# Node-row statistics of a graph layer on ScalarE's accumulator instead of VectorE's batch-norm statistics

### Which function is being tuned?

```python
def _layernorm(x, axis=-1, eps=1e-05):
    m = jnp.mean(x, axis=axis, keepdims=True)
    v = jnp.var(x, axis=axis, keepdims=True)
    return (x - m) / jnp.sqrt(v + eps)
...
    edge_index = jnp.stack([src, dst])
    xn = _layernorm(x, axis=-1)
    x = x + _L0_gnn_ref(xn, edge_index, ...) + _L0_mix_ref(xn[None], ...)[0]
    x = x + _L0_ffn_ref(_layernorm(x, axis=-1)[None], ...)[0]
```

### What was edited?

VectorE's 50 `bn_stats` and the arithmetic on their results go. ScalarE sums each row with the accumulator output of a Copy, makes minus the mean, and sums the squared deviations with the accumulator output of a Square whose bias is minus the mean: two instructions a tile, each behind a wait for the last but one. For tiles 0 to 17 (EARLY = 18) it does so before the sort's blocks, once X is in. For tiles 18 to 49 it does so between the units: six of these instructions after each of the first units, until all 64 are done. VectorE makes the variances and the normalisers in two groups; the second group's steps stand in sort blocks 3 and 4. The inverse deviation is exp(-0.5 ln(var)) on ScalarE, refined by the same step as before, instead of a square root and a reciprocal. The bias rows move between `choose(1)` and `choose(2)`. ScalarE's copy of WT comes after the early statistics.

```diff
@@ -154,14 +154,16 @@
             tile2_at = a.at
             tile2 = a.take(128, JW, 2, dtype=F16)
             p = Arena(rest, tile2_at, a.at)
-            stats = p.take(R, T, 6)
-            mean, var, rstd, shift = p.take(R, T), p.take(R, T), p.take(R, T), p.take(R, T)
+            row_sum, less_mean, squares = p.take(R, T), p.take(R, T), p.take(R, T)
+            var, rstd, shift = p.take(R, T), p.take(R, T), p.take(R, T)
+            unused = p.take(R, D, dtype=BF16)
             ks_sum, mins = p.take(R, D), p.take(128, 4)
             edge_buf = a.take(128, SLOTS, 64, 2, dtype=I32)
             slot_buf = a.take(128, SLOTS, GC, dtype=I32)
             v2i, v2h = a.take(128, 64, dtype=I32), a.take(128, 64, dtype=I32)
             seg = a.take(128, GC, T + 1)
             seg_sum = a.take(128, GC)
+            unused2 = a.take(R, D, dtype=BF16)
             re_at = a.at
             re = a.take(R, 2, 2, D)
             row_part = Arena(rest, re_at, a.at).take(65, ROW_W, dtype=BF16)[:, 0:ROW_W]
@@ -231,8 +233,10 @@
             bv = b.take(1, D)
             HOT_FREE = -(-b.at // (BW * T // 2))
             LATE = UNITS[9][0]
-
-            weights_in, mix_made, ra = sem("weights_in"), sem("mix_made"), sem("dve_setup_step")
+            EARLY = UNITS[5][0]
+            SUMS_AT = (EARLY * 2 + 1, T * 2 + 2)
+
+            weights_in, mix_made, row_sums = sem("weights_in"), sem("mix_made"), sem("row_sums")
             scattered = [sem(f"scattered{u}") for u in range(SLOTS)]
             item_made, items_psum, items_copied = sem("item_made"), sem("items_psum"), sem("items_copied")
             prep_psum, WT_done, row_done, va_done = sem("prep_psum"), sem("WT_done"), sem("row_done"), sem("va_done")
@@ -566,11 +570,46 @@
                             act.dma_start(to, of).then_inc(weights_in, 16)
                     assert len(loads) == 12
 
+                    act.preload_act_table_set("natural_log_exp_and_others")
+                    made = [0]
+
+                    def counted_sum(ins):
+
+                        made[0] += 1
+                        ins.then_inc(row_sums, 1)
+
+                    def statistics(lo, hi):
+
+                        for t in range(lo, hi):
+                            act.wait_ge(row_sums, max(made[0] - 1, 0))
+                            counted_sum(act.activation((unused, unused2)[made[0] % 2], X[:, t, :], ACT.Copy,
+                                                       accum_out=row_sum[:, t:t + 1]))
+                            if t % 3 == 2:
+                                yield
+                        act.wait_ge(row_sums, made[0])
+                        counted_sum(act.activation(less_mean[:, lo:hi], row_sum[:, lo:hi], ACT.Copy, scale=-1.0 / D))
+                        act.wait_ge(row_sums, made[0])
+                        for t in range(lo, hi):
+                            act.wait_ge(row_sums, max(made[0] - 1, 0))
+                            counted_sum(act.activation((unused, unused2)[made[0] % 2], X[:, t, :], ACT.Square,
+                                                       bias=less_mean[:, t:t + 1], accum_out=squares[:, t:t + 1]))
+                            if t % 3 == 2:
+                                yield
+
+                    def inverse_deviations(g, lo, hi):
+
+                        act.wait_ge(stats_done, g + 1)
+                        act.activation(shift[:, lo:hi], var[:, lo:hi], ACT.Ln).then_inc(std_done, 1)
+                        act.wait_ge(std_done, 2 * g + 1)
+                        act.activation(rstd[:, lo:hi], shift[:, lo:hi], ACT.Exp, scale=-0.5).then_inc(std_done, 1)
+
+                    act.wait_ge(x_in, 32)
+                    act.wait_ge(hot_done, NB)
+                    for _ in statistics(0, EARLY):
+                        pass
+                    inverse_deviations(0, 0, EARLY)
                     act.wait_ge(prep_psum, 2)
                     act.copy(WT[:, :, 0:D], bank[0].rearrange("p (c n) -> p c n", c=DC)).then_inc(WT_done, 1)
-                    act.wait_ge(stats_done, 1)
-                    act.activation(rstd, var, ACT.Sqrt).then_inc(std_done, 1)
-                    act.preload_act_table_set("natural_log_exp_and_others")
 
                     def normalise(t):
 
@@ -608,12 +647,23 @@
                     act.wait_ge(norm_ready, 1)
                     act.wait_ge(slots_empty, 16)
                     normalise(0)
+                    later = statistics(EARLY, T)
                     for t in range(T):
                         turned(t)
+                        if t + 1 == EARLY:
+                            act.wait_ge(norm_ready, 2)
                         if t < T - 1:
                             normalise(t + 1)
                         key_parts(t)
                         table_rows(t)
+                        if t < EARLY - 4:
+                            for _ in range(2):
+                                next(later, None)
+                        if t == EARLY - 4:
+                            for _ in later:
+                                pass
+                            assert made[0] == SUMS_AT[1]
+                            inverse_deviations(1, EARLY, T)
 
                 @block.vector
                 def _(dve):
@@ -800,11 +850,6 @@
                         step(dve.tensor_reduce(scal[:, 0:1], in_use, AX, ALU.add))
                         step(dve.tensor_copy(rounds, scal[:, 0:1]))
 
-                    def statistics(lo, hi):
-
-                        for t in range(lo, hi):
-                            dve.bn_stats(stats[:, t, :], X[:, t, :]).then_inc(ra, 1)
-
                     def bias_rows():
 
                         m = [0]
@@ -833,32 +878,30 @@
                         part(dve.tensor_tensor(row3[64:65], brow[64:65], row_part[64:65], ALU.subtract))
                         assert m[0] == ROW_STEPS
 
-                    def normalisers():
-
-                        dve.wait_ge(ra, T)
-                        mo, me = stats[:, :, 4], stats[:, :, 1]
-                        step(dve.tensor_tensor(mean, me, mo, ALU.add))
-                        step(dve.tensor_tensor(shift, me, mo, ALU.subtract))
-                        step(dve.tensor_scalar(mean, mean, 0.5, None, ALU.mult))
-                        step(dve.tensor_tensor(shift, shift, shift, ALU.mult))
-                        step(dve.tensor_tensor(var, stats[:, :, 2], stats[:, :, 5], ALU.add))
-                        step(dve.tensor_scalar(var, var, 1.0 / D, LN_EPS, ALU.mult, ALU.add))
-                        dve.scalar_tensor_tensor(var, shift, 0.25, var, ALU.mult, ALU.add).then_inc(stats_done, 1)
-                        bias_rows()
-                        dve.wait_ge(std_done, 1)
-                        step(dve.reciprocal(rstd, rstd))
-                        step(dve.tensor_tensor(shift, rstd, rstd, ALU.mult))
-                        step(dve.tensor_tensor(shift, shift, var, ALU.mult))
-                        step(dve.tensor_scalar(shift, shift, -0.5, 1.5, ALU.mult, ALU.add))
-                        step(dve.tensor_tensor(rstd, rstd, shift, ALU.mult))
-                        dve.scalar_tensor_tensor(shift, mean, -1.0, rstd, ALU.mult, ALU.mult).then_inc(norm_ready, 1)
-
-                    dve.wait_ge(x_in, 32)
-                    statistics(0, T)
+                    def variances(g, lo, hi):
+
+                        dve.wait_ge(row_sums, SUMS_AT[g])
+                        dve.tensor_scalar(var[:, lo:hi], squares[:, lo:hi], 1.0 / D, LN_EPS, ALU.mult, ALU.add
+                                          ).then_inc(stats_done, 1)
+
+                    def normalisers(g, lo, hi):
+
+                        r, f = rstd[:, lo:hi], shift[:, lo:hi]
+                        dve.wait_ge(std_done, 2 * g + 2)
+                        step(dve.tensor_tensor(f, r, r, ALU.mult))
+                        step(dve.tensor_tensor(f, f, var[:, lo:hi], ALU.mult))
+                        step(dve.tensor_scalar(f, f, -0.5, 1.5, ALU.mult, ALU.add))
+                        step(dve.tensor_tensor(r, r, f, ALU.mult))
+                        dve.tensor_tensor(f, less_mean[:, lo:hi], r, ALU.mult).then_inc(norm_ready, 1)
+
                     item_flags()
-                    normalisers()
-                    for g in range(GPB):
+                    for g in range(2):
                         choose(g)
+                    bias_rows()
+                    for g in range(2, GPB):
+                        choose(g)
+                    variances(0, 0, EARLY)
+                    normalisers(0, 0, EARLY)
                     for k in range(NB):
                         split_places(k)
                         if k:
@@ -868,6 +911,10 @@
                         for i in range(2 if k + 1 < NB else 0):
                             choose(GPB * (k + 1) + i)
                         spread(k, 1)
+                        if k == 3:
+                            variances(1, EARLY, T)
+                        if k == 4:
```

(2 more changed lines are left out.)

### Where does the old version spend its time?

How to read it: one execution, slowest core, us unless ns; L and a number is a source line. 1 busy time by engine, 2 the same in 40 slices (tenths; PEclk the granted TensorE clock), 3 DMA queues, 4 the chain that set the end, 5 groups by cost and what they waited for, 6 DMA issues and landing times. The chain is left out here.

```text
span 1661.4 us, 27111 instructions
## 1 busy us (share of the span) xinstructions
PE 1408.8 (85%) x8248; PEld 1075.2 (65%) x8248; DVE 1306.0 (79%) x3967; ACT 675.0 (41%) x1882; POOL 1103.7 (66%) x1196
## 2 busy tenths in 40 slices
PE   5399989976788888898888888888888988887898
PEld 3277767764466666666666666666666666665587
DVE  8899979972588878878888888878787887785344
ACT  0143434420454544545555555545454454541100
POOL 1068888886777777777777777777777777740000
PEclk9599999995598999989999899999999998889799
DMA  9011112114444444444444444444444444420572
GB/s 232 7 55 48 53 42 60 50 42 104 107 123 124 124 125 124 124 126 124 123 124 123 119 124 124 125 124 125 124 124 123 125 123 125 120 76 19 173 225 76
DMA packets 106335, 180.09 MB, mean 108 GB/s; under 512 B 29198, under 2 KB 77709, under 8 KB 106189
## 3 DMA queue, kind: packets, MB, share of 16 engines
q0 software_dynamic: 44384, 113.26, 26.4%
q1 hardware_dynamic: 45391, 44.28, 9.8%
q10 hardware_dynamic: 16414, 20.81, 3.7%
HBM read 142.98 MB, written 35.29 MB: 107 GB/s over the span
## 5 line engine op out<-in xcount | busy, mean ns | idle before, releaser
L1045 POOL DMA_INDIRECT big<-node_table,rest x850 | 819.9, 965 | 245.5 <-issue 231.1
L1130 PE MATMUL psum<-big 128*125 128x257 f32 x1700 | 459.2, 431 | 71.2 <-DVE big L1635 71.2
L1130 PEld LDWEIGHTS psum<-big 128*125 128x125 f32 x1700 | 358.6, 216 | 143.4 <-DVE big L1635 78.2
L1274 ACT ACTIVATE rest<-big,rest 128x125 f32<-128x125 bf16 x850 | 268.4, 490 | 125.0 <-DVE rest L1583 119.3
L1635 DVE TENSOR_SCALAR big<-big,rest 128x125 f32<-128x125 bf16 x850 | 172.7, 295 | 0.0
L327 POOL DMA_INDIRECT edge_groups<-rest x112 | 143.3, 1280 | 27.3 <-issue 21.9
L1590 DVE TENSOR_REDUCE rest<-rest 128x125 f32<-128x2125 f32 x50 | 118.3, 2367 | 34.2 <-ACT rest L1274 34.2
L1265 ACT COPY big<-psum 125x1024 bf16<-125x1024 bf16 x150 | 103.8, 763 | 9.4 <-PE psum L1107 9.4
L1165 PE MATMUL psum<-big 125*128 125x512 f32 x208 | 100.1, 604 | 0.0
L1151 PE MATMUL psum<-rest,big 128*125 128x512 f32 x208 | 99.7, 601 | 0.0
L1785 PE MATMUL psum<-rest,big 128*125 128x256 f32 x400 | 89.8, 387 | 0.6 <-issue 0.6
(11 more groups left out here) (394 smaller groups left out, 2636.2 us busy)
## 6 DMA issues: line engine op xcount, KB each, us to landing
big<-node_table,rest POOLq DMA_INDIRECT x850
slice_weights<-rest ACTq DMA_DIRECT2D x52, 252.0 KB, 2.9
big<-slice_weights SPq DMA_DIRECT2D x50, 252.0 KB, 3.6
node_table<-big SPq DMA_DIRECT2D x50, 126.0 KB
normalised_turned<-big SPq DMA_DIRECT2D x50, 125.0 KB
rest<-normalised_turned SPq DMA_DIRECT2D x50, 125.0 KB, 2.5
out_dram<-rest ACTq DMA_DIRECT2D x50, 125.0 KB
X<-in_x_dram SPq DMA_DIRECT2D x1, 5600.0 KB
```

Of the source, the lines that this page charges most:

```text
L1045: pool.indirect_dma_start(Gt[:, u, q * TW:(q + 1) * TW], None, table, bass.IndirectOffsetOnAxis(ap=item[:, u, 2 * q:2 * q + 1], axis=0)).t ...
L1130: mm = pe.matmul(bank[bAgg][0:R, 0:D + 1], P[:, u, q, :], Gt[:, u, q * TW:q * TW + D + 1], start=q == 0, stop=q == Q - 1)
L1274: act.activation(V[:, :, q], O[:, u, q, 0:R], ACT.Copy, scale=score[:, u, q:q + 1]).then_inc(s_v, 1)
```

### How long did it take before?

| | us |
|---|---|
| median of 3 runs | 1660.43 |
| lowest, highest | 1659.92, 1663.63 |
| profiled execution, its time | 1663.14 |
| profiled execution, its span | 1661.4 |

### What did the forecast say?

The prediction took VectorE to set the pace where the change acts, with TensorE close behind in the blocks. It summed 12.7 - 7 - 2 to about 4 us gained: 1656.5 us, range 1647 to 1667.

### Faster or slower?

Change in run time: +0.59%.

The change makes the kernel slower: 1670.29 us (median of 11 runs, 1661.97 to 1680.09) against 1659.88 us (median of 11 runs of before, 1656.49 to 1663.63). The ratio is 1.0059, 95% interval 1.0042 to 1.0076, about 10 us. The profiled execution of after took 1667.49 us, its span 1665.7 us.

What follows compares the result with a forecast made beforehand.

Steps and rivals of the forecast that it cites:

- Ahead of the blocks: Before the first sort block: without statistics on VectorE, blocks begin at about 67 us instead of 79.7, 12.7 us gained.
- The cost of one ScalarE instruction: Statistics on ScalarE ahead of the blocks: 0.47 us for each of 36 instructions, 17 us, ending at 64.
- the strongest way to the other side: Accumulator makes each ScalarE instruction 0.7 us: blocks begin at 75, gaps overrun slack by 12, near 1670 us; no separate chance.
- Work between the units: In the sort blocks: about five directly following units each come 2.2 us later, 11 us on TensorE, 7 lost after slack.
- The slack of TensorE: In the sort blocks: TensorE's slack takes about 4 of the 11 us by which directly following units are delayed.
- The second group: In the sort: the second group's variance and normaliser steps and the wait before tile 18 cost 2 us.

### Why was the prediction wrong?

The prediction was 1656.5 us, about 4 us faster; the kernel became about 10 us slower. The main cause is shown: the 64 ScalarE instructions that stand between the units (a unit is the work for one tile of rows) cost 16.9 us in sort blocks 0 and 1 (55.2 us instead of 38.2), more than the 13.4 us that the earlier start of the blocks had gained. With the same instructions moved to places where TensorE has `put` and `ranks` to do, the two blocks took 39.1 us and the kernel 1653.72 us; with the instructions alone added to the old kernel the two blocks took 51.1 us and the kernel 1672.35 us (old kernel in the same comparison 1660.94).

- **Ahead of the blocks: right.** The prediction had the first block at about 67 us instead of 79.7, 12.7 us gained. It began at 66.30, 13.4 us gained. ScalarE began at 48.07 where 47 had been assumed and ended its 36 instructions near 64.5 as forecast, since each was a little cheaper.
- **The cost of one ScalarE instruction: close, a little high.** The estimate was 0.47 us each. In the trace they follow each other every 0.40 us (Copy) and 0.49 (Square), the accumulator read of 0.19 us included, which overlaps the activations. The Trainium skill, page "ScalarE: Activation LUTs", section "What ACT_TABLE_LOAD costs", gives 186 ns + 0.833 ns an element for one activation with immediate operands and about 93 ns more for each pointer operand. For 256 elements that is an estimate of 0.40 and 0.49 us, and the busy times in the trace agree (0.40 and 0.49). So the case in which an instruction takes 0.7 us, named as the strongest way to the other side, did not happen; that the time it gave, near 1670, was the time measured is chance.
- **Work between the units: the step that failed.** The prediction priced it at 7 us: five units that directly follow another, each 2.2 us later by ScalarE's instructions alone, less 4 us of slack, with nothing set down for TensorE's clock. It cost 16.9 us in blocks 0 and 1, which hold four of the five. The instructions came out near their price; what failed is the clock, and the slack below with it.
- **How the loss divides.** From unit 0 to unit 7 TensorE took 51.9 us there instead of 33.3, 18.6 more. Where TensorE's matmuls before the gap ran at full clock, the following unit came 2.5 us later (first gap, instructions added to the old kernel), 2.4 (second gap, with filler matmuls), 1.6 (first gap of block 1) and 3.4 (second gap of block 1, with fillers, where nine instructions stand and not six): 9.9 us together, where four times 2.2 is 8.8. The other 8.7 of the 18.6 us, by this estimate, is the clock, the term put at nothing without a reason. The four key matmuls of a unit took 1.91 us where they had taken 1.03, the level of 1.2 instead of 2.4 GHz, after waits of 2.95 us for ScalarE. In block 0 the turned tiles came 7.1 and 6.9 us apart (ScalarE's copies at 67.85, 74.93 and 81.87 us) where they had been 3.0 apart (81.98, 84.95 and 87.93). Six instructions are 2.4 us of these 4; the rest is ScalarE waiting 1.78 and 0.60 us for two products of the slow TensorE where it had waited 0.78 and not at all. What a run shows of this by itself is less: with twenty matmuls of zeros in each wait the key matmuls behind it took 1.03 us again and the two blocks 51.1 us instead of 55.2, so at least 4 of the 16.9 us came through the clock. They did not hold it everywhere (0.92 instead of 0.84 from 80 to 122 us, 0.99 in the kernel before). The Trainium skill, page "TensorE: Matmul & The Clock Gate", section "What's actually happening", says that "the default state is throttled, and activity releases the throttle"; the trace agrees, with 0.57 granted from 82 to 86 us after 4 us in which TensorE was busy for 1.33.
- **The slack of TensorE: too generous.** The prediction let slack swallow 4 us, without a working; the stretch that it showed, with TensorE busy 40.46 of 45 us, leaves 4.5. Of the 18.6 us that TensorE lost over the two blocks VectorE lost 16.9, so only 1.7 were swallowed, and VectorE waited 6.87 and 7.91 us for ranks at their ends. What counts is the lead of the ranks over VectorE inside one block, not a mean of busy time. The fifth following unit lies in block 2: it came 2.2 us later (5.91 us behind the unit before it instead of 3.72), and the block took 21.7 us, no more than its 22.2 before.
- **The second group: not isolated.** 2 us had been set aside. Blocks 4 and 5 took 21.8 and 21.7 us instead of 19.7 and 19.8, and ScalarE waited 8.14 us in block 4 for the normalisers before tile 18. But other blocks moved as much both ways (block 7 took 18.7 us instead of 25.1), so that all from block 2 to the end comes to 2.2 us more is no proof of the 2.
- **What stays open.** The sort ends 5.8 us later in the traces, and the two profiled executions differ by 4.3 us (1667.49 and 1663.14), while the ratio of the runs says about 10. The one of before lay near the top of its runs, the one of after in the lower half of its own. Behind the sort the six traces of this study took from 1281.6 to 1287.8 us with the same instructions, and no run says why. The runs of after scatter more (1661.97 to 1680.09), and the extremes go with the granted clock of the whole run: 0.917 at 1661.97, 0.899 at 1680.09. Where in the span this scatter arises was not seen.

The theory that the earlier start itself harms, by meeting TensorE at a low clock, is refuted: with 18 tiles on ScalarE ahead of the blocks, 32 on VectorE ahead of them, and nothing between the units, the first block began at 73.56 us, blocks 0 and 1 took 39.2 us, and the kernel took 1655.52 us, 0.31% less than before (0.16 to 0.45%). With the instructions moved behind `put` and `ranks` it began at 65.83 us, earlier than in the change, and the two blocks took 39.1 us. The first unit's key matmuls took 1.91 us in both of these runs too, but with no gap behind it the second unit's took 1.03.

### What carries over to other kernels?

When work is moved to an engine with idle time, look at where in that engine's order its idle time lies. In the first blocks of the kernel before, ScalarE waited 3.6 to 3.8 us for the next unit's key product where `put` and `ranks` stood between the units and 0.8 where the units followed directly, and the same 64 instructions cost 0.9 us in the first two blocks in the one place and 16.9 when spread over both. Price a gap in TensorE's chain with the matmuls behind it at the lower clock as well. And take slack as the lead of the late product over its consumer within one block, not as a mean of busy time.

### What did the runs show of the hardware?

- An activation with an accumulator output is followed by ACTIVATION_READ_ACCUMULATOR, 0.19 us; at 125x256 the pairs follow each other every 0.40 us (Copy) and 0.49 us (Square with a column bias), against 16.43 us / 50 = 0.33 us for one batch-norm statistics instruction of VectorE, which does the work of both.
- Four matmuls of 128x256 f32 took 1.03 us at full clock and 1.91 us behind TensorE's waits of 2.95 us for ScalarE; the granted clock was 0.57 from 82 to 86 us, behind the second of them.
- With twenty matmuls of 128 columns (1.28 us, zeros as weights) in such a wait, the unit behind them began at full clock (1.03 instead of 1.91 us), but its later matmuls could still fall to the lower one (1.89 us at 80.89), and from 106 to 114 us the clock was 0.79.
